# A whole slot for one neighbour in the other tile, arrays laid out by pair, and a new order of work in a graph kernel on one core

### What is the reference?

```python
mask = (adj > 0.0).astype(x.dtype)
W1a, W1b = (W1[:F], W1[F:])                       # F = 64, H = 192, O = 64
xj_proj = x @ W1a
diff = x[:, :, None, :] - x[:, None, :, :]
h = jax.nn.relu(xj_proj[:, :, None, :] + diff @ W1b + b1)
hm = jnp.einsum('bjkh,bjk->bjh', h, mask)
deg = jnp.sum(mask, axis=-1)
out = _layernorm(x + hm @ W2 + deg[..., None] * b2)
```

### What was edited?

- One "other" piece (128 columns per tile, neighbours of the other tile alone) takes the place of the rest piece of cap 128. Its selection compares the slot numbers with a row of constants instead of one number. There are still 11 pieces and the units keep their indices; caps 70 and 18 become 72 and 16.
- adj, x and out are laid out on the host by pair and partition, so that each partition's data of a load or store is contiguous (4 KB for adj, 1 KB for x and out).
- The order of loads, the order of calls in `body`, prologue and epilogue of all engines, and the number of filling matmuls (`keep_busy`) in PE's prologue are changed. The loop runs over pairs 4 to 11 instead of 4 to 9.

```diff
-OWN = 2
+OWN, OTHER = 2, 1
-CAPS = [128, 118, 96, 70, 48, 28, 18, 10] + [SMALL] * NSMALL
+CAPS = [118, 96, 72, 48, 28, 16, 10] + [SMALL] * NSMALL
-PIECES = ([("own", j, P, 1) for j in range(OWN)] + [("rest", s, CAPS[s], 1) for s in range(BIG_SLOTS)]
+PIECES = ([("own", j, P, 1) for j in range(OWN)] + [("other", 0, P, 1)] + [("rest", s, CAPS[s], 1) for s in range(BIG_SLOTS)]
...
+            first_beyond=np.broadcast_to(
+                np.array([MARK + sum(c > r for c in CAPS) for r in range(P)])[None, :], (P, P)),
...
-                    slots = slotT[:, :, :].rearrange("p (g k) (t r) -> p g (k t) r", g=2, t=NT)[:, :, 0::NT + 1, :]
-                    eng.tensor_scalar(to, slots, float(MARK - OWN + s), None, ALU.is_equal).then_inc(hot_ready, 1)
+                    slots = slotT[:, :, :].rearrange("p (g k) (t r) -> p g (k t) r", g=2, t=NT)
+                    if kind == "own":
+                        eng.tensor_scalar(to, slots[:, :, 0::NT + 1, :], float(MARK - OWN + s), None,
+                                          ALU.is_equal).then_inc(hot_ready, 1)
+                    else:
+                        eng.tensor_tensor(to, slots[:, :, 1:1 + NT, :],
+                                          first_beyond.unsqueeze(1).unsqueeze(1).broadcast_to([P, 2, NT, P]),
+                                          ALU.is_equal).then_inc(hot_ready, 1)
...
-                        last = eng.matmul(b[:, at:at + P], (before_own if k == t else before)[:, :],
+                        last = eng.matmul(b[:, at:at + P], before[:, :],
...
-                eng.dma_start(adj_sb[pair.side][:, :, :], adj_v[pair.data]).then_inc(adj_loaded[pair.side], 16)
+                eng.dma_start(adj_sb[pair.side][:, :, :].rearrange("p c n -> p (c n)"), adj[pair.data]).then_inc(adj_loaded[pair.side], 16)
...
             def body(pair, has=always):                       # SP's
-                old, third, fifth = pair.at(-1), pair.at(3), pair.at(5)
+                old, second, third, fourth = pair.at(-1), pair.at(2), pair.at(3), pair.at(4)
+                if has(2):
+                    load_xT(second)
+                if has(3):
+                    load_x(third)
+                if has(4):
+                    load_adj(fourth)
                 if has(-1):
                     store(old)
-                if has(5):
-                    load_adj(fifth)
-                if has(3):
-                    load_xT(third)
-                    load_x(third)
...
-            keep_busy(12)                                     # PE's prologue
+            keep_busy(14)
             eng.wait_ge(consts_loaded["half"], 16)
             keys(Pair(0, 0))
+            keep_busy(18)
             add_weights_up()
-            keep_busy(12)
+            keep_busy(1)
             turn_masks(Pair(0, 0), 0)
             turn_masks(Pair(0, 0), 1)
+            keep_busy(1)
+            add_x_up()
             number_slots(Pair(0, 0), 0)
-            set_banks()
-            add_x_up()
             sort_x(Pair(0, 0))
             excess_tail(Pair(0, 0))
             number_slots(Pair(0, 0), 1)
+            keep_busy(1)
             hidden_u_main(Pair(0, 0))
             hidden_u_tail(Pair(0, 0))
+            keep_busy(3)
             hidden_v(Pair(0, 0))
+            set_banks()
+            excess_main(Pair(0, 0))
             keys(Pair(0, 1))
+            turn_masks(Pair(0, 1), 0)
+            turn_masks(Pair(0, 1), 1)
...
```

More of the change, by code:

```diff
@@ L213, in at, with build @@
         return Pair(self.i, self.offset + distance, self.general)
[L216 to L219, removed]
+def build(nc, x, x_pairs, xT, adj, weights, half, single, general_consts, out):
     with ExitStack() as ctx:
@@ L621, in body @@
             def body(pair, has=always):
[L622 to L626, removed]
-                if has(2):
[L628 to L636, removed]
+                old, second, third = pair.at(-1), pair.at(2), pair.at(3)
+                if has(2):
+                    degree_bias(second)
                 if has(-1):
@@ L639, in body @@
                     centre(old)
+                if has(2):
+                    low_v(second, 0)
+                if has(3):
+                    degrees(third)
+                if has(-1):
+                    scale(old)
+                if has(2):
+                    low_v(second, 1)
+                if has(3):
+                    corrections(third)
+                if has(2):
+                    residual(second)
             eng.memset(zeros[:, :], 0.0).then_inc(zeros_set, 1)
@@ L644, in _ @@
             degrees(Pair(0, 0))
+            degree_bias(Pair(0, 0))
             corrections(Pair(0, 0))
@@ L819, in body @@
             def body(pair, has=always):
-                older, old, new, second = pair.at(-2), pair.at(-1), pair.at(1), pair.at(2)
+                older, old, new = pair.at(-2), pair.at(-1), pair.at(1)
+                if has(-1):
+                    seed(old, "main", 3)
+                if has(1):
+                    ranks(new)
+                if has(-1):
+                    seed(old, "main", 4)
+                if has(0):
+                    high_v(pair, 1)
+                if has(-1):
+                    seed(old, "tail", 2)
+                    seed(old, "tail", 3)
+                if has(1):
+                    copy_maskT(new, 0)
+                if has(-1):
+                    seed(old, "main", 5)
+                    seed(old, "main", 6)
+                if has(1):
+                    copy_maskT(new, 1)
+                if has(-1):
+                    clamp_small(old, "tail")
                 if has(0):
@@ L831, in body @@
                 if has(0):
-                    seed(pair, "tail", 1)
+                    copy_permT(pair)
+                if has(-2):
+                    deviation(older)
                 if has(1):
@@ L837, in body @@
                     seed(pair, "main", 1)
+                    seed(pair, "tail", 1)
                     seed(pair, "main", 2)
-                    copy_permT(pair)
                 if has(1):
@@ L842, in body @@
                     high_v(new, 0)
[L843 to L848, removed]
+                if has(-1):
+                    copy_y(old)
                 if has(1):
                     full_v(new, 1)
[L851 to L869, removed]
             eng.wait_ge(consts_loaded["single"], 16)
@@ L888, in _ @@
+            copy_maskT(Pair(0, 15), 0)
+            clamp_small(Pair(0, 13), "tail")
+            seed(Pair(0, 13), "main", 6)
+            copy_slots(Pair(0, 15), 0)
+            copy_maskT(Pair(0, 15), 1)
+            seed(Pair(0, 14), "tail", 0)
+            seed(Pair(0, 14), "main", 0)
+            clamp_small(Pair(0, 13), "main")
             copy_permT(Pair(0, 14))
-            seed(Pair(0, 14), "tail", 0)
-            clamp_small(Pair(0, 13), "main")
-            seed(Pair(0, 14), "main", 0)
@@ L903, in _ @@
+            seed(Pair(0, 14), "tail", 1)
+            seed(Pair(0, 14), "main", 2)
+            high_v(Pair(0, 15), 0)
+            high_v(Pair(0, 15), 1)
+            full_v(Pair(0, 15), 0)
             seed(Pair(0, 14), "main", 3)
+            seed(Pair(0, 14), "tail", 2)
+            full_v(Pair(0, 15), 1)
             seed(Pair(0, 14), "main", 4)
-            full_v(Pair(0, 15), 0)
-            high_v(Pair(0, 15), 0)
+            seed(Pair(0, 14), "tail", 3)
+            seed(Pair(0, 14), "main", 5)
@@ L1188, in body @@
             def body(pair, has=always):
-                old, new, second = pair.at(-1), pair.at(1), pair.at(2)
+                new, second, third = pair.at(1), pair.at(2), pair.at(3)
                 if has(0):
-                    excess_main(pair)
-                if has(-1):
-                    gather(old, "tail", 2)
-                    gather(old, "tail", 3)
+                    gather(pair, "tail", 2)
+                    gather(pair, "tail", 3)
+                if has(2):
+                    turn_masks(second, 1)
@@ L1195, in body @@
                 if has(1):
-                    turn_masks(new, 0)
-                if has(-1):
-                    gather(old, "main", 5)
+                    turn_perm(new)
+                if has(2):
+                    number_slots(second, 0)
+                if has(0):
+                    gather(pair, "main", 5)
+                    gather(pair, "main", 6)
+                if has(2):
+                    sort_x(second)
+                    excess_tail(second)
                 if has(1):
-                    turn_masks(new, 1)
@@ L1201, in body @@
-                if has(-1):
-                    gather(old, "main", 6)
+                    gather(new, "tail", 0)
+                if has(2):
+                    number_slots(second, 1)
                 if has(1):
-                    number_slots(new, 0)
-                    sort_x(new)
-                    excess_tail(new)
+                    gather(new, "main", 0)
+                if has(2):
+                    hidden_u_main(second)
```

(150 more changed lines are left out.)

313 lines of the change are left out of this document (134 added, 179 removed).

### What did one profiled run look like?

How to read it: one execution, slowest core, us unless ns; L and a number is a source line. 1 busy time by engine, 2 the same in 40 slices (tenths; PEclk the granted TensorE clock), 3 DMA queues, 4 the chain that set the end, 5 groups by cost and what they waited for, 6 DMA issues and landing times. The chain is left out here.

```text
span 271.8 us, 9164 instructions
## 1 busy us (share of the span) xinstructions
PE 249.9 (92%) x2690; PEld 196.4 (72%) x2690; DVE 240.1 (88%) x788; ACT 225.3 (83%) x740; POOL 98.4 (36%) x264
## 2 busy tenths in 40 slices
PE   7764999999999999999998999999999999999970
PEld 2433667888777786878787787868787878877770
DVE  4787789999999999999999899999999988987941
ACT  2435799999899989989898999899899999987720
POOL 0013122244352342433432533434334435332264
PEclk9975799999999999999999999999999999999985
DMA  7983021000405050321305040403213020200012
GB/s 218 341 259 96 4 51 68 19 4 8 135 2 137 2 134 4 71 66 23 112 0 135 0 135 0 125 12 80 63 28 112 15 47 2 59 5 2 0 25 61
DMA packets 28839, 18.09 MB, mean 67 GB/s; under 512 B 17664, under 2 KB 28032, under 8 KB 28800
## 3 DMA queue, kind: packets, MB, share of 16 engines
q1 hardware_dynamic: 28800, 17.63, 23.3%
HBM read 15.52 MB, written 2.10 MB: 65 GB/s over the span
## 5 line engine op out<-in xcount | busy, mean ns | idle before, releaser
L1523 DVE SCALAR_TENSOR_TENSOR sums<-ring,sums 128x256 f32<-128x256 f32 (+9 forms) x320 | 113.2, 392 | 13.0 <-PE ring L1147 11.2
L1147 PE MATMUL ring<-hot,vh 128*128 128x128 bf16 (+8 forms) x704 | 120.9, 272 | 0.9 <-ACT ring L791 0.5
L1147 PE MATMUL ring<-hot,vl 128*128 128x128 bf16 (+8 forms) x704 | 119.3, 269 | 0.0
L791 ACT COPY ring<-u_sb 128x72 f32<-128x72 f32 (+15 forms) x288 | 80.6, 336 | 2.8 <-DVE sums L1523 2.3
L1147 PEld LDWEIGHTS ring<-hot,vh 128*128 128x128 f16 (+1 forms) x704 | 58.4, 102 | 15.2 <-issue 4.1
L591 POOL TENSOR_TENSOR vl<-vf,vh 128x384 f16<-128x384 f32 x32 | 30.2, 944 | 91.6 <-ACT vh L749 64.0
L1147 PEld LDWEIGHTS ring<-hot,vl 128*128 128x128 f16 (+1 forms) x704 | 58.4, 102 | 4.8
L1499 DVE TENSOR_SCALAR hot<-slotT 128x1024 bf16<-128x1024 f16 (+7 forms) x128 | 37.7, 336 | 0.0
L786 ACT COPY ring<-u_sb 128x512 f32<-128x512 f32 x48 | 28.8, 601 | 0.7 <-DVE sums L1523 0.7
L699 ACT ACTIVATE junk<-bx,key 128x128 bf16<-128x128 f32 x64 | 22.7, 371 | 6.1 <-PE bx L981 6.1
L707 ACT CAST maskT<-bx 128x512 bf16<-128x512 f32 x32 | 18.6, 586 | 9.6 <-PE bx L999 8.9
(11 more groups left out here) (97 smaller groups left out, 441.3 us busy)
## 6 DMA issues: line engine op xcount, KB each, us to landing
adj_sb<-adj SPq DMA_DIRECT2D x16, 512.0 KB, 4.1
x_all<-x SPq DMA_DIRECT2D x4, 512.0 KB, 7.7
x_sb<-x SPq DMA_DIRECT2D x16, 128.0 KB, 3.4
xT_sb<-xT SPq DMA_DIRECT2D x16, 128.0 KB, 3.8
out<-o_sb SPq DMA_DIRECT2D x16, 128.0 KB, 2.1
wts<-weights SPq DMA_DIRECT2D x1, 417.0 KB, 4.6
cst_general<-general SPq DMA_DIRECT2D x1, 256.0 KB, 6.8
cst_half<-half SPq DMA_DIRECT2D x1, 137.0 KB, 3.4
```

Source lines behind the costliest of these rows:

```text
L791: last = eng.copy(view(pair, part, unit, piece), v if slots == 1 else v.unsqueeze(3).broadcast_to([P, n, cap, slots]))
L1147: return eng.matmul(to if part == "main" else to[g * HT:g * HT + HT], values, selection, start=False, stop=final, skip_group_check=True)
L1523: eng.scalar_tensor_tensor(out=to, in0=view(pair, part, unit, piece), scalar=0.0, in1=to, op0=ALU.max, op1=ALU.add).then_inc(added[part], 1)
```

### How fast was the old version?

| | before |
|---|---|
| median of 3 runs | 274.21 us |
| the profiled execution, its own time | 273.6 us |
| its span | 271.8 us |
| mean granted PE clock | 0.959 |
| PE busy | 249.9 us (92%) |
| DVE busy | 240.1 us (88%) |
| ACT busy | 225.3 us (83%) |
| POOL busy | 98.4 us (36%) |

### Faster or slower?

New time over old: 0.963, so faster.

| | before | after |
|---|---|---|
| median | 274.62 us (273.86 to 276.47, 4 runs) | 264.37 us (263.75 to 266.38, 4 runs) |
| ratio, 95% interval | 1 | 0.963 (0.956 to 0.970) |
| profiled execution, its own time; span | 273.6; 271.8 us | 266.4; 264.6 us |
| PE, DVE, ACT busy | 249.9, 240.1, 225.3 us | 245.1, 236.1, 224.2 us |

The change takes 10.2 us off the median, 3.7%. A fourth run of before is in its median. The profiled execution of after was the longest of its four, so the two traces account for 7.2 us of it. PE's busy time of after holds the added fillings: without them it was 238.0 us.

The account below looks back on a forecast made before the run. The prediction took PE and DVE, both full in the steady part, to bound the kernel. Its terms were 274.2 - 4 - 2 - 3 + 2.4 = 267.6 us; it predicted 267.5 us, between 261.0 and 274.0 us.

Parts of the forecast that it names:

- What PE loses there pays only as far as DVE can follow.: Steady part, 100 to 120 us: PE busy 19.35, DVE 19.44 of 20 us, so PE's savings count only as DVE allows.
- 0.6 us less PE work per pair: PE's matmuls: the whole piece saves 0.41 us in main and 0.2 us in tail, about 10 us in 16 pairs.
- DVE gets 2.4 us more: DVE's selections: a compare of two tensors replaces the 0.45 us selection, +0.15 us per pair, 2.4 us in all.
- 4 us back from DVE's idle time in the steady part: Steady part of 180 us: DVE idles about 0.6 us in each 20, 5.4 us, of which 4 us were expected back.
- 3 us from the head: From 20 to 30 us: fillings holding PE at full clock save up to half of 5.91 us, contiguous loads a little.
- 2 us from the last three pairs: From 220 us on: PE full (20.00), DVE at 17.23, so PE's saving of 0.6 us counts in each of three pairs.
- The way to the other side: Steady part: DVE binds, its new order meets PE's worse, 0.3 us new wait per pair; 278 us; slower by over 1%: 0.10.

### Why was the prediction right in its time and wrong in part of its reasons?

The time was forecast at 267.5 us, between 261 and 274, and was 264.4 us (ratio 0.963, 0.956 to 0.970). The sum behind it came close partly by luck, as errors of both signs cancel: it had too little for the steady part and too much for the head and for the end.

**The main cause.** In the kernel before, a pair took 14.92 us in the steady part, and three limits lay close together. (1) A ring through the DMA queue set that period. SP issued the loads of x behind a store that waits for POOL's scaling of the output, x landed 3.4 us after its issue, and PE waited for it in each of nine pairs (3.3 us in all). With the loads issued ahead of the store and nothing else changed, the waits were gone, the period was 14.54 us and the kernel took 269.2 us (ratio 0.981). With the contiguous arrays alone the period was 14.60 us and the time 268.8 us (0.979). Each is about half of the whole gain; as both open the same ring, they do not add up. (2) and (3) stood at about 14.5 us a pair: PE's columns (with the old pieces and contiguous arrays PE was busy 20.00 of 20 us), and DVE, one of whose selections stood still for 0.42 us in each pair while POOL scaled. In the old order of work with the new piece and the contiguous arrays, PE had room (19.25 of 20 us), and the pairs without a wait for x still took 14.5 us. With the reciprocal that releases the scaling moved behind the selections, and the loads ahead of the store, no selection met the scaling: 14.08 us a pair and 262.0 us (0.959). The new piece paid only with the other two limits out of the way: alone it gave 271.6 us (0.990) at 15.03 us a pair, while the whole change without it took 271.6 us (0.989) and with it 264.4 us, at 14.83 and 14.28 us a pair.

**"What PE loses there pays only as far as DVE can follow."** The two engines were rightly seen as equally full (PE 19.35, DVE 19.44 of 20 us), but the list of limits was too short. PE's wait for the load of x is in the trace of before and was left out of the working. 0.37 us a pair looks small, yet a wait that returns in every pair at the same instruction can belong to a ring that sets the period; here, with the ring open, the period fell by 0.32 to 0.38 us.

**0.6 us less PE work per pair, 10 us in all.** Right: with the new piece alone PE's busy time fell by 10.2 us, and the new main unit takes 0.44 us where the 256-column unit took 0.87. What these 10 us are worth depends on the rest: 2.9 us of time with the old order and arrays, and none of them in the steady part; 7.2 us with the new ones (271.6 to 264.4).

**DVE gets 2.4 us more.** The reason was wrong. The compare of two tensors was priced from one that writes f32 in 0.69 us, and 0.15 us a pair was added for it. It took 445 ns in place of a selection of 450 ns, so nothing is added. With the piece alone DVE's busy time did rise, by 1.6 us, but through another instruction: the selection that grew from 560 to 576 elements stood still for longer under POOL's work (594 ns for 465). With the whole change DVE's busy time fell, from 240.1 to 236.1 us, as the selections no longer meet POOL's long operations: the three groups that did took 22.0 us before and their like 15.0 us after. A busy share does not show such standing still. The Trainium skill, "VectorE: DVE Perf Modes", section "The perf-mode tier table", lets a compare of two tensors with 16-bit operands in SBUF run at twice the rate of one in f32; 416 ns against 682 ns (one input and the output in f32) for 512 elements agrees in direction.

**4 us back from DVE's idle time in the steady part.** Too small: the ten periods between two pairs' scalings shrank by 6.4 us, through the ring's end and the free selections besides PE's columns.

**3 us from the head, by fillings that hold the clock and "contiguous loads a little".** This is the step that failed most clearly. The granted clock from 20 to 30 us did rise from 0.50 to 0.84, but the first scaling came only 1.3 us sooner. Nor are the fillings shown to be what raised it: with the added ones taken out again it was 1.00 there, and the kernel took 263.7 us (ratio 0.968, 0.961 to 0.974) against 264.4 us (0.963, 0.956 to 0.970), which is no difference. The contiguous arrays, put at a little, were worth 5.7 us alone (274.5 to 268.8); in the traces 3.2 of their 4.9 us lie in the ten periods of the steady part and 1.5 us in the head.

**2 us from the last three pairs.** Not seen: from the scaling of pair 10 to the end it takes 56.8 us against 56.3. The new piece does save there (55.6 against 56.3 us with it alone in the old order; 56.8 against 57.7 us in the new order). The new order of work probably gives that away: with the old pieces and the contiguous arrays the end takes 57.7 us in the new order and 56.2 us in the old one. No run changed the closing order alone.

**The way to the other side**, a new wait of 0.3 us per pair where DVE's new order meets PE's, did not come at that size: between 60 and 200 us DVE's waits for PE fell from 4.8 to 0.7 us, and PE got a wait for DVE of 1.5 us in eight pairs.

Of the rest of the new order (the moved gathers, seeds and adds) nothing is shown to help: the kernel with the piece, the arrays and only two moved calls is at 0.959 (0.955 to 0.964) against 0.963 (0.956 to 0.970) for the whole change. What stays open is where the 3 us between the traces' 7.2 and the medians' 10.2 us lie, since only one execution of each kernel was traced. They go with the granted clock: the traced execution of after had a mean of 0.960, the other three had 0.967 to 0.973 and were 1.5 to 2.6 us shorter. As the clock was 1.00 from 40 to 200 us in the trace, the difference is probably in the head or the end.

### What carries over to other kernels?

Look for waits that return once in each round at the same instruction, however short, and follow them round: here the queue tied every load behind a store to the work that the store waited for. Try the loads ahead of the store, then ask what the next limit is. An engine's busy share contains the time in which it stands still inside an instruction, so compare the mean of a form with its shortest, and look at what POOL does at that moment before work is taken off it. Where several limits lie within 3% of each other, as 14.92 and 14.5 us here, parts of a change are not worth their sum: measure them together and one by one.

### What did the runs show of the hardware?

- A selection of DVE (f16 in, bf16 out, a constant compared) under which a POOL operation starts is held up: three of them took 0.81 us with the scaling starting under them and 0.39 us without it. DVE's adds with one operand in PSUM did not get longer under POOL's work: in the kernel before, the adds of 512 elements took 680 to 692 ns, 34 of them with POOL at work (684 ns in the mean) and 11 with POOL idle (689 ns). The Trainium skill, "SBUF — State Buffer", section "Who interferes with whom", says that DVE and GpSimd share a port pair as an exclusive lock, taken by a tensor-scalar operation of DVE in its two-port modes but not by an instruction with at most one SBUF input outside them; these rows agree.
- Moving one 0.17 us reciprocal behind four short instructions made the kernel 7 us slower (281.2 us) with the loads issued behind the store: PE's waits for x grew from 3.3 to 12.0 us.
- With packets of 1 KB instead of 256 B, 128 KB of x landed in 3.1 us instead of 3.4, issued close behind the loads of adj and xT. With 256 B packets and issued 12 us after those two loads and ahead of the store, it landed in 2.2 us, and with 1 KB packets at such a place in 2.0 to 2.1 us. What was in flight beside it counted for more than the packet. The Trainium skill, "DMA: Bandwidth & Descriptors", section "Why small descriptors are slow (HBM only)", puts a fixed cost on each packet, 27% for one of 256 B on this chip; the 0.3 us agree in direction.
- The clock granted in the head is not the same in two kernels with the same opening: from 20 to 30 us it was 0.50 before and 0.67 with the reciprocal moved, and the first scaling came at 66.3 and 65.9 us. With the new opening it was 0.84 with the added filling matmuls and 1.00 without them.
